# Joining the phases of a layer-norm, attention and FFN kernel: barriers between projection, heads, tail and batches replaced by waits on single counters

**Trace summary.** How to read it: one execution, slowest core, us unless ns; L and a number is a source line. 1 busy time by engine, 2 the same in 40 slices (tenths; PEclk the granted TensorE clock), 3 DMA queues, 4 the chain that set the end, 5 groups by cost and what they waited for, 6 DMA issues and landing times. The chain is left out here.

```text
span 1020.9 us, 18503 instructions
## 1 busy us (share of the span) xinstructions
PE 973.9 (95%) x6344; PEld 794.0 (78%) x6344; DVE 710.1 (70%) x1438; ACT 562.7 (55%) x1179; POOL 342.9 (34%) x587
## 2 busy tenths in 40 slices
PE   4969999999999998999979999999999999989997
PEld 3848788888888876788858778888888888778886
DVE  7684788989888877734473648888888888643333
ACT  3321677776777767722243237777677776743221
POOL 1997245556553442000000104444344443310000
PEclk9998999999999999999979999999999999999999
DMA  8986522323224204951137922222323222161111
GB/s 246 340 237 231 123 54 74 84 73 80 58 75 125 74 22 126 349 196 62 42 104 275 302 62 55 83 74 73 85 53 81 77 74 53 43 282 69 62 42 41
DMA packets 62316, 118.96 MB, mean 117 GB/s; under 512 B 6032, under 2 KB 23056, under 8 KB 61968
## 3 DMA queue, kind: packets, MB, share of 16 engines
q1 hardware_dynamic: 62224, 117.79, 37.6%
HBM read 75.56 MB, written 41.94 MB: 115 GB/s over the span
## 5 line engine op out<-in xcount | busy, mean ns | idle before, releaser
L942 DVE TENSOR_TENSOR p_lo<-stage,p_hi 128x512 f16<-128x512 f32 (+2 forms) x288 | 190.5, 662 | 54.7 <-ACT p_hi L670 53.1
L660 ACT ACTIVATE stage<-s 128x512 f32<-128x512 f32 (+2 forms) x288 | 151.5, 526 | 97.6 <-PE s L1171 97.5
L1206 PE MATMUL f<-xt_hi,w_lo 128*128 128x512 f32 x512 | 202.6, 396 | 0.0
L1206 PE MATMUL f<-xt_hi,w_hi 128*128 128x512 f32 x512 | 202.6, 396 | 0.0
L1206 PE MATMUL f<-xt_lo,w_hi 128*128 128x512 f32 x512 | 202.5, 395 | 0.0
L670 ACT ACTIVATE p_hi<-stage 128x512 f16<-128x512 f32 (+2 forms) x288 | 159.4, 553 | 11.8 <-POOL stage L537 8.8
L537 POOL TENSOR_SCALAR_AFFINE_SELECT stage<-stage 128x128 f32<-128x128 f32 x192 | 70.0, 372 | 247.7 <-ACT stage L660 247.7
L1171 PE MATMUL s<-qk_st 98*128 98x512 f32 (+2 forms) x384 | 145.9, 380 | 4.1 <-ACT stage L660 2.7
L930 DVE CUSTOM_DVE_ANT_0 m<-m,causal 128x1024 f32<-128x1024 f32 (+3 forms) x128 | 131.4, 1026 | 19.1 <-PE m L1155 13.4
L544 POOL TENSOR_TENSOR w_lo<-w,w_hi 128x256 fp32r<-128x256 f32 x128 | 95.9, 768 | 53.1 <-ACT w_hi L688 36.4
L1206 PEld LDWEIGHTS f<-xt_hi,w_hi 128*128 128x128 f32 x512 | 97.1, 190 | 16.7
(11 more groups left out here) (145 smaller groups left out, 1865.6 us busy)
## 6 DMA issues: line engine op xcount, KB each, us to landing
qk_st<-qk_stacks SPq DMA_DIRECT2D x96, 256.0 KB, 4.4
qk_stacks<-qk_hi SPq DMA_DIRECT2D x64, 256.0 KB, 3.2
w<-w1w SPq DMA_DIRECT2D x32, 512.0 KB, 3.5
qk_stacks<-qk_lo SPq DMA_DIRECT2D x32, 256.0 KB, 3.4
xb<-x SPq DMA_DIRECT2D x8, 512.0 KB, 6.4
wht_in<-w SPq DMA_DIRECT2D x4, 1024.0 KB, 7.6
w_butterflied<-wht_in SPq DMA_DIRECT2D x4, 1024.0 KB, 6.3
stage<-w_butterflied SPq DMA_DIRECT2D x16, 256.0 KB, 4.1
```

The costliest lines, as they stand in the source:

```text
L660: act.activation(expd[q % NE][:, 0:end - need], SB[q % 2][:, 0, need - start:end - start], ACT.Exp).then_inc(exp_done, 1)
L942: dve.tensor_tensor(p_lo[q % NP][:, 0:end - need], expd[q % NE][:, 0:end - need], p_hi[q % NP][:, 0:end - need], ALU.subtract).then_inc(p_ ...
L1206: mm = pe.matmul(F[m][:, 0, :], w, v, start=k == 0, stop=k == GMM - 1)
```

**Starting point.**

- median of three runs: 1025.2 us
- the profiled execution: 1022.59 us, span 1020.9 us
- TensorE busy: 973.9 us (95%)
- VectorE, ScalarE, GpSimd busy: 710.1, 562.7, 342.9 us
- mean granted TensorE clock: 0.986 of full speed
- DMA traffic: 118.96 MB, mean 117 GB/s

**Reference program.**

```python
# x (2, 1024, 512); 16 heads of 32; FFN width 2048; all float32
xn = layernorm(x, eps=1e-5)
q, k, v = xn @ Wq.T, xn @ Wk.T, xn @ Wv.T            # per head
s = softmax(causal(q @ k.T / sqrt(32))) @ v          # all heads, then
s = s @ Wo.T
hidden = fwht(silu(xn @ W1.T) * (xn @ W3.T))         # Walsh-Hadamard over 2048
g = silu(hidden @ W2.T)
out = x + s * g
```

**Patch.** All barriers but the last one go, and each piece of work waits for the counters of just the data and the space that it uses. To make this possible some tiles move to other places in SBUF, and PSUM banks are given out in another order: `group_bank` for the projection, four banks instead of two for the token transposes (`xt_bank`), and banks X and O instead of F0 and F1 for the W2 transform (`had_bank`). The stack of Q and K in DRAM holds each part once (two stores for each group instead of three), and the load of a stack picks the parts by a strided slice. The row maxima of the first head begin one V group later, and three fills of stack rows with ones move from the last Q/K groups on VectorE to the V groups. One of the W2 slab loads moves behind the first stack loads, and the last stage of slab 2 on GpSimd moves into head 0. The first two context transposes and their splits move to the end of `heads`. Batch 1's statistics and normalisation move into batch 0's second FFN tile pair; its first four weight loads come ahead of the last two output stores, and its first four weight splits, token transposes and their splits are placed inside the last FFN tile. `g_hi` and `g_lo` are each two tiles, loaded in halves for batch 1.

Layout lines, the pure renaming of tiles and most unchanged lines are cut.

```diff
--- before.py
+++ after.py
@@ -45,6 +45,7 @@
 STACK_LOADS = 3 * 16
+QK_STORES = 2 * 16
...
@@ -61,11 +62,12 @@
 WV_AT = {9: (0, 1), 10: (2, 3)}
-MAX_BEFORE = {0: [0], 1: [1, 2], 2: [3, 4], 3: [5], 4: [6], 5: [7]}
+MAX_BEFORE = {1: [0], 2: [1, 2], 3: [3, 4], 4: [5, 6], 5: [7]}
...
 GMM = 3 * KT
+NORM_AT = [(1, 0), (1, 1)]
...
@@ -86,7 +88,7 @@
-    stacks = nc.dram_tensor("qk_stacks", [2, 3, D, S], F32R, kind="Internal").ap()
+    qk_parts = nc.dram_tensor("qk_parts", [4, D, S], F32R, kind="Internal").ap()
...
@@ -271,7 +275,11 @@
-            return (F[0], F[1], O, X if g < NQK else SB[0])[g % 4][:, 0, :]
+            return (F[0], O if g < NQK else SB[0], X if g < NQK else O, F[1])[g % 4][:, 0, :]
+        def xt_bank(t):
+            return (SB[0][:, 0, :], SB[1][:, 0, :], M[:, 0, :], M[:, 1, :])[t % 4]
...
@@ -282,6 +290,10 @@
+        def had_bank(a):
+            return (X, O)[a % 2][:, 0, :]
...
@@ -294,9 +306,9 @@
-            for part in range(3):
+            for part, of in enumerate((slice(0, 3, 2), slice(0, 4, 3), slice(1, 3))):
                 sp.dma_start(qk_st[n % NH % 3][part * DH:(part + 1) * DH].bitcast(F32),
-                             stacks[:, part, n % NH * DH:(n % NH + 1) * DH, :].rearrange("w d s -> d w s").bitcast(F32)
+                             qk_parts[of, n % NH * DH:(n % NH + 1) * DH, :].rearrange("w d s -> d w s").bitcast(F32)
...
@@ -359,20 +371,22 @@
-            SLABS = {9: (store_slab, 0), 11: (load_slab, 2), 15: (store_slab, 1)}
+            SLABS = {9: (store_slab, 0), 12: (load_slab, 2), 15: (store_slab, 1)}
...
-                for i in range(3, NQ):
+                for i in range(3 if b == 0 else NQ - 1, NQ):
                     load_weight(b, i)
-                    if i == KT + 1:
+                    if i == (KT + 1 if b == 0 else NQ - 1):
+                        if b > 0:
+                            sp.wait_ge(silu_s, b * NT)
...
                     sp.wait_ge(proj_lo_done, b * NG + g + 1)
-                    for part, src in enumerate((qk_hi, qk_lo, qk_hi) if m else (qk_hi, qk_hi, qk_lo)):
-                        sp.dma_start(stacks[m, part, o * P:(o + 1) * P, c * W:(c + 1) * W].bitcast(F32),
+                    for part, src in enumerate((qk_hi, qk_lo)):
+                        sp.dma_start(qk_parts[2 * m + part, o * P:(o + 1) * P, c * W:(c + 1) * W].bitcast(F32),
...
@@ -382,21 +396,22 @@
                         for i in range(NB):
-                            sp.wait_ge(qk_stored[i], (b * (NQK // NB) + (FIRST_HEAD_GROUP - i) // NB + 1) * 48)
+                            sp.wait_ge(qk_stored[i], (b * (NQK // NB) + (FIRST_HEAD_GROUP - i) // NB + 1) * QK_STORES)
+                        if b > 0:
+                            for i in range(2):
+                                sp.wait_ge(y_stored[i], 1 + b * (NT // 2) * 16)
...
                 for i in range(NB):
-                    sp.wait_ge(qk_stored[i], (b + 1) * (NQK // NB) * 48)
+                    sp.wait_ge(qk_stored[i], (b + 1) * (NQK // NB) * QK_STORES)
...
                     load_slab(3)
-                if b > 0:
-                    for i in range(2):
-                        sp.wait_ge(y_stored[i], 1 + b * (NT // 2) * 16)
...
                 after(sp, w13_lo_done, 4 * n)
+                after(sp, wo_lo_done, n // NH * KT)
...
@@ -414,10 +429,10 @@
                         load_w13(n + 2)
+                    if j + 1 < NH:
+                        store_maxima(n + 1)
...
                         store_slab(2)
-                    if j + 1 < NH:
-                        store_maxima(n + 1)
...
@@ -445,11 +460,16 @@
                                 sp.dma_start(g_dram[part, :, a - 5, :].bitcast(F32),
-                                             src[:, a - 5, :].bitcast(F32)).then_inc(g_stored, 16)
+                                             src[(a - 5) // (JT // 2)][:, (a - 5) % (JT // 2), :].bitcast(F32)
+                                             ).then_inc(g_stored, 16)
...
                     sp.wait_ge(g_stored, 2 * JT * 16)
-                    for part, dst in ((0, g_hi), (1, g_lo)):
-                        sp.dma_start(dst[:].bitcast(F32), g_dram[part].bitcast(F32)).then_inc(g_in, 16)
+                    sp.wait_ge(pv_done, B * NH * NS)
+                    for half in range(2):
+                        for part, dst in ((0, g_hi), (1, g_lo)):
+                            sp.dma_start(dst[half][:].bitcast(F32),
+                                         g_dram[part, :, half * (JT // 2):(half + 1) * (JT // 2), :].bitcast(F32)
+                                         ).then_inc(g_in[half], 16)
...
@@ -468,6 +489,9 @@
                         load_x(tp * 2 + (i + 2), i)
+                if b + 1 < B:
+                    for i in range(3, NQ - 1):
+                        load_weight(b + 1, i)
...
@@ -479,11 +503,9 @@
                 project(b)
-                end_phase(sp, 3 * b + 1)
                 heads(b)
-                end_phase(sp, 3 * b + 2)
                 tail(b)
-                end_phase(sp, 3 * b + 3)
+            end_phase(sp, 1)
...
@@ -522,9 +544,9 @@
-            def transform_slab(s):
-                for st in range(4):
+            def transform_slab(s, stages=4):
+                for st in range(stages):
...
@@ -567,6 +589,8 @@
                             w13_low(n + 1, piece)
+                            if n == 0:
+                                slab_step(2, 3, piece // 2, piece % 2)
...
@@ -585,11 +611,9 @@
                 if b == 0:
-                    transform_slab(2)
-                end_phase(pool, 3 * b + 1)
+                    transform_slab(2, 3)
                 heads(b)
-                end_phase(pool, 3 * b + 2)
-                end_phase(pool, 3 * b + 3)
+            end_phase(pool, 1)
...
@@ -609,30 +633,31 @@
+            def xt(b, t):
+                act.wait_ge(xt_ps, b * NT + t + 1)
+                if b > 0 and t == 0:
+                    act.wait_ge(h_used[0], 1 + b * NT)
+                act.activation(xt_hi[:, :, t * P:(t + 1) * P], xt_bank(t).rearrange("p (k c) -> p k c", k=KT),
+                               ACT.Copy).then_inc(xt_hi_done, 1)
             def project(b):
-                def xt(t):
-                    act.wait_ge(xt_ps, b * NT + t + 1)
-                    act.activation(xt_hi[:, :, t * P:(t + 1) * P],
-                                   SB[t % 2][:, 0, :].rearrange("p (k c) -> p k c", k=KT), ACT.Copy
-                                   ).then_inc(xt_hi_done, 1)
...
                     if b > 0 or g >= NB:
-                        act.wait_ge(qk_stored[g % NB], (b * NQK + g) // NB * 48)
+                        act.wait_ge(qk_stored[g % NB], (b * NQK + g) // NB * QK_STORES)
...
                     root(b, 0)
-                for t in range(TPC):
-                    xt(t)
-                    split_weight(b, t)
-                root(b, 1)
+                    for t in range(TPC):
+                        xt(b, t)
+                        split_weight(b, t)
+                    root(b, 1)
...
                 for t in range(TPC, NT):
-                    xt(t)
+                    xt(b, t)
...
@@ -703,6 +728,9 @@
                 act.preload_act_table(ACT.Exp)
+                act.wait_ge(split_lo, split_no(b, NQ))
+                for i in range(NB):
+                    act.wait_ge(qk_stored[i], (b + 1) * (NQK // NB) * QK_STORES)
...
@@ -722,6 +750,15 @@
                         maxima_hi(n0 + MT_PLAN[g - 1])
+                    if g >= SLOTS + 2 and g - SLOTS - 2 < 2:
+                        ct_high(b, g - SLOTS - 2)
+            def ct_high(b, t):
+                act.wait_ge(ct_ps, b * NT + t + 1)
+                if t >= 2:
+                    act.wait_ge(attn_ps, b * NT + t - 1)
+                act.activation(ct_hi[t % 2][:], SB[t % 2][:, 0, :].rearrange("p (k c) -> p k c", k=KT),
+                               ACT.Copy).then_inc(ct_hi_done, 1)
...
@@ -737,29 +774,30 @@
+                def attn_copy(t):
+                    act.wait_ge(attn_ps, b * NT + t + 1)
+                    act.activation(ctx_nat[:, t, :], M[:, t % 2, :], ACT.Copy).then_inc(attn_done, 1)
                 if b == 0:
+                    act.wait_ge(pv_done, NH * NS)
...
                     w2_high(1)
-                for t in range(NT + 1):
+                for t in range(NT):
+                    if t >= 1:
+                        attn_copy(t - 1)
                     if t < NT:
-                        act.wait_ge(ct_ps, b * NT + t + 1)
-                        if t >= 2:
-                            act.wait_ge(attn_ps, b * NT + t - 1)
-                        act.activation(ct_hi[t % 2][:], SB[t % 2][:, 0, :].rearrange("p (k c) -> p k c", k=KT),
-                                       ACT.Copy).then_inc(ct_hi_done, 1)
-                        if t == NT - 1:
+                        if t + 2 < NT:
+                            ct_high(b, t + 2)
+                        if t == NT - 2:
...
```

(181 more changed lines are left out.)

2 lines of the change are left out of this document (removed).

**Predicted.** TensorE, busy 973.9 of 1020.9 us, was taken as the bound; gains of 11.1, 10.1 and 4.7 us sum to 25.9, less 0.7 kept back, giving 1000 us, with 989 to 1011 holding it 8 times in 10.

**After the run.** The edit saved 2.7% of the run time.

The kernel after takes 994.8 us (median of four runs, 994.38 to 995.51) against 1024.5 us before (median of four, 1023.15 to 1025.71). The ratio is 0.9729, with a 95% interval of 0.971 to 0.9748: 29.7 us faster. The profiled execution has a span of 992.7 us, 28.2 us less than before.

A forecast was written before the change was run, and what follows sets the result against it.

The forecast's parts named there:

- new waits: Across the kernel: 0.7 us kept back because VectorE and ScalarE do batch 1's splits between the last FFN tile's own steps.
- slow matmuls: Matmul time lost to a lowered clock: 2.8 us in batch 0's projection, 3.4 between batches, 1.4 at heads to tail.
- The first head's stack in batch 0's projection: Batch 0's projection: 9.8 us stack wait and 2.8 us of slow matmuls go, 1.5 us idle remains; gain 11.1 us.
- remaining idle of 1.5 us: Batch 0's projection: TensorE runs dry at 66.5 us, but the gap-filling V group needs Wv's last split, done at 68.0.
- Batch 0 to batch 1: Joint between batches: split waits of 4.4 and 2.3 us go into the last FFN tile, slow matmuls return 3.4; gain 10.1 us.
- Heads to tail: Heads-to-tail joints, twice: barrier waits of 3.3 us in all go and slow matmuls give back 1.4 us; gain 4.7 us.
- late masks: Head 0: GpSimd's slab steps delay its masks, part of the no-gain case of about 1028 us; same 0.03, slower 0.02.

**Why the forecast held, and which of its terms did not.**

The main cause of the 29.7 us is that TensorE no longer runs dry at two joints. In batch 0's projection 10.9 us went (103.30 to 92.38 us up to the first W1/W3 matmul of the heads), and from the last `down` matmul of batch 0 to the first W1/W3 matmul of batch 1's heads 13.9 us (84.02 to 70.12). Both were idle time with a halved clock behind it. The time, 994.8 us, lies in the forecast range of 989 to 1011, 5 us below the 1000 us that was named: 25.2 us were forecast (25.9 less 0.7 kept back for new waits) and the span gave 28.2. Where the forecast was right in sum it was partly by luck: errors of opposite sign in single terms cancelled, as told below.

- **What bounds it.** The forecast took TensorE as the limit and looked only for its idle time and for matmuls at half clock. That held: of 28.2 us, 16.9 are idle time and 11.3 busy time (973.9 to 962.6 us with the same 6344 matmuls). The forecast had 17.6 us of idle time (18.3 less the 0.7) and 7.6 us of slow matmuls. The idle time was about right; the slow matmuls were put 3.7 us too low, of which 1.7 us are a slow stretch in batch 1's heads that had no term, and about 2 us were not traced.
- **The first head's stack in batch 0's projection.** Forecast 11.1 us, gained 10.9. The reason given had a wrong part: it counted on a third fewer stores together with the slab load moved behind the stack. With a third store for each group put back alone nothing was lost (ratio 0.9725 against 0.9729), nor did it add anything beside the slab load. What counts is when TensorE comes to the first W1/W3 matmul of the heads, 92.4 us in the kernel after and 103.3 us before. With the 1 MB slab load alone put back ahead of the stack that was at 98.2 us, with the row maxima alone put back ahead of the first V group at 95.7 us, with both at 98.9 us, and with these two, the third store and the fills of ones together at 102.1 us, with TensorE waiting 9.6 us for the stack. The last kernel was 10.9 us slower in all, but 1.4 us of that is a wait in batch 1's projection, which the order of the maxima brings back too. So the term has several parts that overlap: with both of the first two back the joint is 6.5 us longer, where the single ones add up to 9.1. Whether the third store or the fills make the step from 98.9 to 102.1 us was not separated, and the last 1.2 us were not found. The remaining idle of 1.5 us, for the last split of Wv, was measured at 1.7 us.
- **Batch 0 to batch 1.** Forecast 10.1 us, gained 13.9 by the length of the stage: mechanism right, size short. The sum took in the waits of 4.4 and 2.3 us and 3.4 us of slow matmuls, and all three came as forecast (8.2 us of idle time went in all, and 3.5 us of slow matmuls). It left out a third wait in the same projection, 1.4 us for a Q/K split. That one went because the row maxima now begin one V group later: with only their order put back the wait was there again. Most of what is left of the difference is no gain: 16 transposes, about 1.7 us, moved into the last FFN tile of batch 0. The runs show that this joint needed both steps. With all barriers back and the work left where it is now, TensorE idled 3.4 us here. With the work moved back and no barrier it idled 6.5 us and the kernel was 8.4 us slower. Both together were not tried.
- **Heads to tail.** Forecast 4.7 us for both, gained 3.8, and here the sum hides two errors. By its terms batch 0 should have given 3.1 us (a barrier wait of 1.7 and 1.4 of slow matmuls) and batch 1 1.6 us; they gave 0.4 and 3.4. The slow matmuls of batch 0 went as forecast, but its tail now also holds batch 1's first 16 transposes, and waits for splits of 2.3 us in all remain in it, where 1.1 us of such waits stood beside the barrier. In batch 1 a wait of 1.2 us for a context split, which had no term, fell to 0.5 us, and about 0.9 us is work that moved into the heads. With the barriers back each of these two joints waited 1.9 us in place of 0.5, and the kernel was 10.2 us slower in all.
- **Heads.** No term was forecast for them, and both moved. Those of batch 1 gained 2.4 us; of these about 1.7 us are a slow stretch in the drain of the last head (four microseconds at a granted clock of 0.73, 0.50, 0.50 and 0.56), which the kernel before had and the kernel after has not; it came back when the barriers were put back. Those of batch 0 lost 2.8 us. The forecast named the slab stage moved into head 0 as a danger, but by late masks. It is another way: GpSimd's stage reads SBUF beside VectorE's splits of the probabilities, which then took 1.15 to 1.73 us where they take 0.28 to 0.79 with the stage moved out, and TensorE waited 1.6 us for a row maximum. With the stage out of head 0 those heads took 291.4 us again, where they took 293.1 to 295.2 us in all nine kernels that have it there. The Trainium skill, "SBUF — State Buffer", section "Who interferes with whom", says that a VectorE instruction with two inputs in SBUF contends with a GpSimd instruction that reads SBUF; both kinds of instruction here are of that form, and the trace agrees.
- **The clock.** The forecast priced the half clock behind a wait by the rows of before. For the three stretches that it priced this held: 2.8, 3.5 and 1.5 us went, where 2.8, 3.4 and 1.4 were forecast. The runs agree with the principle: behind 9.6 us of idle a stretch ran at a mean clock of 0.73, behind 6.5 us at 0.63, behind 3.4 us at 0.59, and behind the 1.7 us of idle that the kernel after has in batch 0's projection it stayed at full speed. But the length of the wait alone does not give the price. Behind 9.8 us of idle, before, the same place ran at 0.51, behind 9.6 us at 0.73; behind a wait of 3.2 us the clock was at 0.50 for 3 us, behind one of 2.8 us it stayed at 1.00. The Trainium skill, "TensorE: Matmul & The Clock Gate", section "What's actually happening", says that the clock is at one of two levels by how busy TensorE has been; the traces agree, with 1.00 and 0.50 in stretches that lie within one level.

What stays open: the last 4.4 us of the first joint (3.2 us between the third store and the fills, 1.2 us not found), and how much the whole kernel gains with the slab stage moved out of head 0. Its time, 992.6 us, has a ratio of 0.9714 (0.9684 to 0.9745), which overlaps that of the kernel after; only the heads of batch 0 are clearly shorter. The new banks and places of tiles, which had to come with the change, were never put back by themselves.

**What to carry to other kernels.**

A barrier costs the busiest engine what lies between its last piece and its next, not the barrier itself: 3.4 us here with the next batch's preparation done early, and still 6.5 us without any barrier where it was not. Price each joint by its idle time plus the busy time at a lowered clock behind it. And test the parts of such a term one by one and together, since their costs can overlap (5.8 and 3.3 us alone, 6.5 us together), and look in the trace where each cost lies: one edit of the order cost something in both batches, where only one was looked at.

**What the runs showed of the hardware that was not expected.**

- Two 128x512 splits on VectorE took 1.41 and 1.73 us beside a GpSimd tensor operation in place of 0.68 and 0.79 us, and one of 128x128 took 1.15 us in place of 0.28: more than a doubling from an engine that is busy for 35% of the span.
- The granted clock fell also without a barrier or a long wait. In the kernel before, the drain of batch 1's last head had two waits of 1.2 and 0.6 us close together (at 885.1 and 886.5 us), and then this stretch:

```profile
888.00:889.00 1.00, 1.00 (x3) 0.81 (x4) 1.00 (x3) 1.00 (x4) 1.00 (x2) 0.50 0.02 8
```

With the barriers put back into the kernel after, the same two waits were 1.2 and 0.5 us long, and the stretch was there again:

```profile
871.00:872.00 1.00, 1.00 (x4) 0.70 (x4) 1.00 (x2) 1.00 (x4) 0.75 (x2) 0.50 0.00 0
```

The kernel after and the eight other kernels without these barriers have waits of 0.4 to 0.8 and 0.5 to 0.6 us at this place, and none of them has the stretch. Why the first wait is longer with the barriers was not looked into, and each kernel was traced once.
